# Closing tiles without state sums, a rearranged end and preamble, and half of the one-hots on GpSimd

### What does this kernel compute?

```python
z = x_flat @ ternary_quant(W_syn).T + b_syn            # [tokens, 1024]
topv, _ = jax.lax.top_k(z, k); thresh = topv[:, -1:]   # k = 102
hidden = jnp.where(z >= thresh, jax.nn.relu(z), 0.0)
...
# second block, attention: sums over j <= t in one sequence
ok = enz * einsum('bhtj,bhjm->bhtm', A, es)            # A = masked q k^T
qv = softmax(ok)
W2 = einsum('bhtm,bhjm->bhtj', qv * enz, es)           # masked
o = einsum('bhtj,bhjd->bhtd', W2, v)
o_g = o * rsqrt(mean(o * o) + EPS) * g_norm_weight * (g * sigmoid(g))
out = o_g.reshape(B, T, H * DV) @ Wo.T
# second block, feed-forward: w = lut[idx], idx of 0..15
h = silu(gate) * up
```

### What was edited?

- In tiles 7 and 15, the last of each sequence, the state products are not computed and not added; tile 7 is written out instead of being an iteration of the loop.
- `p_ok` is gone; who waited for it waits for `p_su`.
- In the two steps after the last tile, PE makes the output product of the last group ahead of the transposes of the group before, ACT squares it at once, and DVE makes the scale, cast and remainder in GpSimd's place.
- GpSimd makes the one-hots of steps 16, 18, ..., 34; DVE passes over them. GpSimd's `l0_parts(1)` comes after these and after the root.
- The high and low halves of the weights get semaphores of their own and other places.

```diff
+POOL_HOT = tuple(range(LUT, 2 * LUT + 4, 2))
...
+                last = min(first + SEQ_TILES - 1, TILES - 2)
+                with eng.Fori(first + 1, last) as i:
                     for g in range(GROUPS):
                         step(i, g)
-            for i in (TILES - 2, TILES - 1):
-                for g in range(GROUPS):
-                    step(i, g)
+                for i in range(last, first + SEQ_TILES):
+                    for g in range(GROUPS):
+                        step(i, g)
...
+        def closes(i):
+            return isinstance(i, int) and i % SEQ_TILES == SEQ_TILES - 1
+        def closed(i, g):
+            return closes(i) and g > 0 or isinstance(i, int) and g == 0 and i > 0 and closes(i - 1)
+        def after(i):
+            return isinstance(i, int) and i == TILES
...
 # PE, table
-                    pe.wait_ge(v_hot, m + 1)
+                    hot_ready(m)        # g_hot for a step of POOL_HOT, else v_hot
...
-            table(*range(LUT, 2 * LUT + 3))
+            table(*range(LUT, 2 * LUT + 2))
...
             mm(bank[:, 6, 0:32], ones_m, w_sq, True, True).then_inc(t_sq, 1)
+            table(2 * LUT + 2)
...
 # PE, scores
-                    ins.then_inc(p_ok, 1)
-                    for h in range(GH):
+                    for h in range(0 if closes(i) else GH):
                         ins = mm(bank[:, 4, 256 + h * M:256 + (h + 1) * M], qk[:, 512 + h * P:512 + (h + 1) * P], es[:, g % 2, h * M:(h + 1) * M], True, True)
                     ins.then_inc(p_su, 1)
...
+                if prv and after(i):
+                    unit(pe, v_w2, i, g - 1)
+                    for h in range(GH):
...
+                    ins.then_inc(p_o, 1)
+                if g == 0 and after(i):
+                    down()
...
-                if prv:
+                if prv and not closed(i, g):
                     for h in range(GH):
                         lo, q = (h % 2) * M, h // 2
                         ins = mm(bank[lo:lo + M, 5, q * P:(q + 1) * P], es[:, p1 % 2, h * M:(h + 1) * M], v_sb[:, p1 % 2, h * P:(h + 1) * P], True, True)
                     ins.then_inc(p_s2, 1)
...
 # ACT
-                copy(w_f16[:, 4 + (b + 1) % 4, 0, :], w_raw[b]).then_inc(c_hi, 1)
+                copy(w_f16[:, 4 + (b + 1) % 4, 0, :], w_raw[b]).then_inc(c_apart, 1)
...
+            w_high_apart(2)
             w_high(2)
-            w_high_apart(2)
+            w_high_apart(3)
...
+                if prv and after(i):
...
+                    copy(o_sb, bank[:, 6:8, 256:512]).then_inc(c_o, 1)
+                    squares(g - 1)
...
 # DVE
+                    if m in POOL_HOT:
+                        continue
...
-                if part == 0:
-                    w_low(2)
-                l0_top(1, range(2 * part, 2 * part + 2))
+                if part != 1:
+                    w_low(2 + part // 2)
+                if part != 2:
+                    l0_top(1, range(2 * part, 2 * part + 2))
+            l0_top(1, [4])
             l0_norm(0, 3)
-            w_low(3)
+            l0_top(1, [5])
...
+                if prv2 and after(i):
...
+                    tt(o, o, small[:, 5, :, None].to_broadcast([P, GH, P]), ALU.mult).then_inc(g_og, 1)
...
+                    dve.tensor_copy(og_part[:, 0, :], o_gated).then_inc(g_og, 1)
...
+                    tt(og_part[:, 1, :], o_gated, og_part[:, 0, :], ALU.subtract).then_inc(g_og, 1)
...
-                    if opens(i):
+                    if closes(i):
+                        dve.sem_inc(v_su, 1)
+                    elif opens(i):
...
-                    if opens(i) and g > 0:
+                    if closed(i, g):
+                        dve.sem_inc(v_s2, 1)
+                    elif opens(i) and g > 0:
...
 # GpSimd
-            l0_parts(1)
-
+            for m in POOL_HOT:
+                n, k = m // LUT, m % LUT
+                if k == 0:
+                    pool.wait_ge(c_idx, n + 1)
+                pool.wait_ge(t_hot, m - 1)
+                ts(hot[:, k % 2, 0:LUT_PARTS[n][1]], idx_b[n], float(k), None, ALU.is_equal).then_inc(g_hot, 1)
             pool.wait_ge(v_scale, 2)
             tt(w_root, w_sum, half_neg[:, 0:4], ALU.pow).then_inc(g_root, 1)
+            l0_parts(1)
...
+            w_low(2)
             l0_norm(0, 0)
             l0_norm(0, 1)
             l0_norm(0, 2)
-            w_low(2)
+            w_low(3)
```

More of the change, by code:

```diff
@@ L280, in build @@
         c_hi = sem("c_hi")
+        c_apart = sem("c_apart")
         v_scale = sem("v_scale")
@@ L304, in build @@
         v_hot = sem("v_hot")
+        g_hot = sem("g_hot")
         t_hot = sem("t_hot")
@@ L358, in build @@
         v_a = sem("v_a")
-        p_ok = sem("p_ok")
         p_su = sem("p_su")
@@ L397, in tiles @@
                     step(first, g)
-                with eng.Fori(first + 1, min(first + SEQ_TILES, TILES - 2)) as i:
+                last = min(first + SEQ_TILES - 1, TILES - 2)
+                with eng.Fori(first + 1, last) as i:
                     for g in range(GROUPS):
                         step(i, g)
-            for i in (TILES - 2, TILES - 1):
-                for g in range(GROUPS):
-                    step(i, g)
+                for i in range(last, first + SEQ_TILES):
+                    for g in range(GROUPS):
+                        step(i, g)
             step(TILES, 0)
@@ L581, in table, with hot_ready @@
             def table(*steps):
+                def hot_ready(m):
+                    if m in POOL_HOT:
+                        pe.wait_ge(g_hot, POOL_HOT.index(m) + 1)
+                    else:
+                        pe.wait_ge(v_hot, m + 1 - sum(p < m for p in POOL_HOT))
                 for m in steps:
@@ L699, in step, with down @@
                     ins.then_inc(p_esT, 1)
-                if g == 0 and has_before(i):
+                def down():
                     reached(pe, v_f, i, V_F, 0)
@@ L705, in step @@
                     ins.then_inc(p_down, 1)
+                if g == 0 and has_before(i) and not after(i):
+                    down()
                 if now:
@@ L776, in step @@
                     scores()
+                if prv and after(i):
+                    unit(pe, v_w2, i, g - 1)
+                    for h in range(GH):
+                        q, w = h // 2, slot(h) * P
+                        ins = mm(bank[:, 6 + h % 2, 256 + q * P:256 + (q + 1) * P], wm[:, w:w + P], v_sb[:, p1 % 2, h * P:(h + 1) * P], not state and q == 0, q == 1)
+                    ins.then_inc(p_o, 1)
+                if g == 0 and after(i):
+                    down()
                 if prv2:
@@ L790, in step @@
                     ins.then_inc(p_ogT, 1)
-                if prv:
+                if prv and not after(i):
                     unit(pe, v_w2, i, g - 1)
@@ L812, in step @@
                                      p2 == 0 and h == 0 and os == ws, p2 == GROUPS - 1 and h == GH - 1 and ws == 1)
+                            if prv and closed(i, g) and h == os == ws == 0:
+                                ins.then_inc(p_s2, 1)
                     ins.then_inc(p_wo, 1)
@@ L993, in w_high @@
                 if n == 1:
-                    act.wait_ge(v_hot, 2 * LUT)
+                    act.wait_ge(v_hot, 2 * LUT - sum(p < 2 * LUT for p in POOL_HOT))
+                    act.wait_ge(g_hot, sum(p < 2 * LUT for p in POOL_HOT))
                 elif n > 1:
@@ L1044, in _ @@
             l0_xT(0)
-            w_high_apart(3)
             def step(i, g):
@@ L1052, in step @@
                     unit(act, p_qkT, i, g)
-                    unit(act, p_ok, i, g - 1)
+                    unit(act, p_su, i, g - 1)
                     copy(qkT[:, 0:512], bank[:, 0, :]).then_inc(c_qkT, 1)
@@ L1067, in step, with squares @@
                     copy(csum[:, g * 256:(g + 1) * 256], bank[:, 3, 0:256]).then_inc(c_cs, 1)
[L1068 to L1073, removed]
+                def squares(n):
+                    unit(act, c_o, i, n, 1, 5)
+                    unit(act, g_r, i, n - 1, 1, 2)
                     for w in range(GH):
@@ L1076, in step @@
                                        accum_out=small[:, 4, w:w + 1]).then_inc(c_o, 1)
+                if prv2 and not (after(i) and g == 1):
+                    if now:
+                        unit(act, g_rope, i, g, 2, 2)
+                    squares(g - 2)
                 if g == 0 and now:
@@ L1093, in step @@
                     wo_high(3, 4)
+                if prv and after(i):
+                    unit(act, p_o, i, g - 1)
+                    unit(act, g_osg, i, g - 2)
+                    unit(act, c_o, i, g - 2, 5, 5)
+                    copy(o_sb, bank[:, 6:8, 256:512]).then_inc(c_o, 1)
+                    squares(g - 1)
                 if prv2:
@@ L1275, in one_hot @@
                     w = LUT_PARTS[n][1]
-                    if k == 0:
+                    if m in POOL_HOT:
+                        continue
+                    if k < 2:
```

(24 more changed lines are left out.)

### What did one profiled run look like?

One profiled execution on the slowest core, in us unless ns is written; L12 is line 12 of the kernel. 1 busy time (PEld: TensorE's weight loads), 2 busy tenths in 40 slices (PEclk: granted clock), 3 DMA queues, 4 the chain that ended last, 5 costly groups with the idle time before them and its releaser, 6 DMA issues.

```text
span 1405.7 us, 29969 instructions
## 1 busy us (share of the span) xinstructions
PE 1312.7 (93%) x10252; PEld 970.2 (69%) x10252; DVE 1224.5 (87%) x1836; ACT 653.1 (46%) x1916; POOL 793.5 (56%) x904
## 2 busy tenths in 40 slices
PE   5776579999999999999999999999999999999996
PEld 3332256777777777777777767777777777777775
DVE  7898898989898999999898999899999989896542
ACT  4356634444444444444444444444444444444452
POOL 3003656565656657565656565665756565656564
PEclk9899899999999999999999999999999999999998
DMA  9260000000000000000000000000000000000000
GB/s 313 86 213 1 8 1 9 1 13 0 7 4 4 7 4 7 4 7 0 11 0 11 1 13 1 6 8 4 7 4 7 0 11 0 7 1 5 2 5 5
DMA packets 20933, 28.09 MB, mean 20 GB/s; under 512 B 2854, under 2 KB 18906, under 8 KB 19852
## 3 DMA queue, kind: packets, MB, share of 16 engines
q1 hardware_dynamic: 20876, 27.36, 5.9%
HBM read 23.16 MB, written 4.19 MB: 19 GB/s over the span
## 4 chain that ended last, share of the span: by engine, by line
PE 69%; DVE 15%; issue 8%; POOL 5%; ACT 1%; DMA 0%; POOLq 0%; DVEq 0%; SPq 0%; ACTq 0%
PE bank L519 61%; PE bank L674 3%; DVE zbuf L1162 3%; DVE top L1165 2%; DVE arena L1434 2%; PE bank L788 1%; PE bank L693 1%; DVE arena L1280 1%; PE bank L542 1%; POOL arena L1717 1%; DVE norm L1194 1%; PE bank L698 1%; POOL norm L1608 1%; POOL norm L1610 1%; POOL arena L1720 1%
## 5 line engine op out<-in xcount | busy, mean ns | idle before, releaser
L874 ACT ACTIVATE arena<-bank 128x512 f32<-128x512 f32 (+3 forms) x400 | 230.4, 610 | 420.4 <-PE bank L788 319.0
L519 PE MATMUL bank<-arena 128*128 128x128 f32 (+3 forms) x3072 | 386.1, 284 | 2.4 <-DVE arena L1468 1.7
L519 PE MATMUL bank<-w_f,x_f 128*128 128x512 f16 x1536 | 357.7, 383 | 5.5 <-POOL w_f L1639 2.3
L519 PEld LDWEIGHTS bank<-arena 128*128 128x128 f32 (+2 forms) x3072 | 327.2, 182 | 32.2 <-issue 3.9
L519 PEld LDWEIGHTS bank<-w_f,x_f 128*128 128x128 f16 x1536 | 147.4, 99 | 167.8 <-ACT arena L874 6.9
L1165 DVE MAX8 top<-zbuf 128x8 f32<-128x1024 f32 x208 | 254.0, 1221 | 9.8 <-DVE zbuf L1162 0.7
L1162 DVE MATCH_REPLACE8 zbuf<-top,zbuf 128x1024 f32<-128x1024 f32 x192 | 232.1, 1209 | 0.2
L1702 POOL TENSOR_TENSOR arena<-arena 128x512 f32<-128x512 f32 x64 | 81.5, 1274 | 240.7 <-DVE arena L1434 239.2
L1473 DVE RECIPROCAL arena<-csum 128x256 f32<-128x256 f32 x64 | 111.3, 1739 | 0.0
L1103 ACT ACTIVATE arena<-arena,small 128x64 f32<-128x64 f32 x256 | 85.5, 336 | 41.9 <-DVE small L1525 41.9
L1710 POOL TENSOR_SCALAR arena<-arena 128x256 f32<-128x256 f32 x64 | 75.3, 1176 | 39.1 <-ACT arena L1115 36.5
(11 more groups left out here) (241 smaller groups left out, 2381.9 us busy)
## 6 DMA issues: line engine op xcount, KB each, us to landing
wo<-in_u SPq DMA_DIRECT2D x4, 512.0 KB, 5.4
x_in<-in_u SPq DMA_DIRECT2D x16, 128.0 KB, 2.0
w_f<-in_wqT SPq DMA_DIRECT2D x2, 1024.0 KB, 5.9
w_f<-in_wvT SPq DMA_DIRECT2D x2, 1024.0 KB, 9.9
arena<-in_wkT SPq DMA_DIRECT2D x2, 1024.0 KB, 4.8
xy_scratch<-wo SPq DMA_DIRECT2D x4, 512.0 KB, 10.4
wo<-in_woT SPq DMA_DIRECT2D x1, 2048.0 KB, 8.3
xy_in<-xy_scratch SPq DMA_DIRECT2D x16, 128.0 KB, 2.0
```

Source lines behind the costliest of these rows:

```text
L519: return pe.matmul(o, lhsT, rhs, start=start, stop=stop)
L874: return act.activation(o, i_, ACT.Copy, scale=scale)
```

### How fast was the old version?

| what | us |
|---|---|
| median of three runs | 1407.51 |
| profiled execution, its own time | 1407.44 |
| its span | 1405.7 |
| PE / DVE / ACT / GpSimd busy | 1312.7 / 1224.5 / 653.1 / 793.5 |
| 90 to 114 us (preamble): PE / DVE / GpSimd busy | 20.15 / 23.88 / 0.00 |
| 122 to 165 us (preamble): PE / DVE / GpSimd busy | 26.60 / 41.54 / 24.75 |
| 640 to 720 us (tiles): PE / DVE / GpSimd busy | 79.66 / 74.44 / 48.33 |
| 560 to 640 us (tiles): PE / DVE / GpSimd busy | 79.65 / 74.15 / 48.49 |
| 1330 to 1378 us (last tile): PE / DVE / GpSimd busy | 48.00 / 24.20 / 30.38 |
| 1378 to 1405 us (end): PE / DVE / GpSimd busy | 16.08 / 3.04 / 11.83 |

### What did the forecast say?

PE was taken to limit the steady stages, single waits the end, DVE the preamble. Terms 8 + 5.5 + 3 = 16.5 us, less 1.5 for GpSimd disturbing DVE, gave 15 us, 1392.5 us; range 1384 to 1412 us.

### Did it help?

Change in run time: +0.65%.

The changed kernel takes 1416.54 us (median of five, 1413.46 to 1418.2) against 1407.41 us: the ratio is 1.0065, with a 95% interval of 1.005 to 1.008. It is slower by 9 us. The loss lies in the preamble; the tiles and the end give part of it back. Points of time that both traces have show it: the second rope product on DVE (the tiles have begun), the additions that finish each tile (`x_in<-bank,scales,x`, 16 of them), and the transposes of the gated output in the last group of the last tile. In the looped tiles the addition carries a register step, and the last of these marks the end of the loops.

A forecast was written before the change was run, and what follows sets the result against it.

The forecast's parts named there:

- a GpSimd one-hot was sized at 1.64 us: Preamble: 1.64 us for 1,376 elements, from the cast's 0.61 us for 512; the one-hots on GpSimd counted as zero.
- the way to slower: Preamble: at 4.5 us a GpSimd one-hot, a pair takes 6.05 us, nine pairs lose 26 us; 1418 us; slower 0.24.
- the 1.6 us up to which the prediction called a GpSimd one-hot free: Preamble: a pair of steps needs the one-hot plus 1.55 us, so GpSimd one-hots up to 1.6 us cost nothing.
- The term for GpSimd disturbing DVE's one-hots: Preamble: 1.5 us in all, taken off the summed gain of 16.5 us.
- Closing tiles: Two closing tiles, eight groups: PE loses about 1.8 us a group, not all returns; 1.0 us a group, 8 us.
- The end: Closing chain: about 3 us from output product, copy and gating pass leaving, some 1.2 us twice from DVE; together 5.5.
- The rest of the preamble: Preamble: 2 us for the root, ahead of a transfer it waited behind, and 1 for the reordered low halves.

### Why was the prediction wrong?

**The main cause.** The ten one-hots on GpSimd cost some 20.5 us: with them back on DVE and all else kept, the kernel took 1394.0 us (ratio 0.992 to before), with them 1416.54 us (1.0065). The loss is in the preamble: the tiles begin 18.3 us later than before. Two mechanisms stand behind it, each shown alone. A DVE pass of the kind of a one-hot waits until a running GpSimd pass of 3.68 us is over: ten passes on GpSimd whose results nobody read made the kernel 21.4 us slower. And the buffer of the even steps goes from GpSimd (3.68 us) to PE (1.35 us, or 2.49 at the lower clock) and back, so a pair of steps takes 5.2 to 6.3 us instead of 3.18: with DVE's wait avoided by another form of its pass, this alone cost 9.4 us beside a control with the same slower form, and some 15 us beside the kernel with the fast one-hots all on DVE. Together they cost 20.5 us and not their sum; DVE is also spared ten one-hots, 4.2 us.

**The step that failed: a GpSimd one-hot was sized at 1.64 us, from a cast, and its term set to zero.** It measured 3.68 us. The cast (0.61 us for 512 elements) is another operation. The nearest row, GpSimd's only wide scalar operation at 1.07 us for 256 elements, would have given 5.8 us and was used only for the way to slower. The measured time lay between, and above the 1.6 us up to which the prediction called a GpSimd one-hot free. Its reason for that limit, that a pair of steps needs the one-hot plus 1.55 us for PE's six matmuls and signals, held: 3.68 + 1.55 is 5.2 us a pair. In the run where DVE's passes did not wait for GpSimd, a pair took 5.16 us with PE at full clock; with PE at the lower clock it took 6.3 us, which the sum left out. The Trainium skill, in "GPSIMD Engine Reference", section 4.1 (Engine selection), calls a one-input operation on this engine roughly line-rate. The trace does not agree for this operation: 3.68 us for 1,376 elements is 2.7 ns an element, where DVE's slower form, with a sum written as well, takes 1.57 us, 1.1 ns an element.

**The term for GpSimd disturbing DVE's one-hots was 1.5 us in all.** It was mis-sized: a single one-hot grew from 0.5 us to 3.6 us, twice that term, and nine passes in the changed kernel are stretched by 18.6 us together. The Trainium skill states the rule in "SBUF — State Buffer", section "Who interferes with whom": a DVE copy, cast or tensor_scalar in a mode that uses both of its ports, and a GpSimd pass, exclude each other for the whole instruction, and the tensor_scalar form that also writes its accumulator stays out of that. The runs agree in both parts: in the run with the unread passes each of the eight stretched DVE one-hots ended 0.37 to 0.41 us after GpSimd's, and the form with a sum took 1.57 to 1.59 us beside GpSimd and 1.56 to 1.58 without it.

**The way to slower was named, and came.** The prediction put a 4.5 us one-hot on GpSimd at 1418 us; the kernel took 1416.54. That the two are so close is luck: with the measured 3.68 us the same sum gives nine pairs of 2.05 us, 18.5 us, and 1411 us. Its mechanism was half of the truth, the hand-over; DVE's wait was the other half. Its chance was given as 0.24, and the range ended at 1412.

**Closing tiles: 8 us forecast, about 4 measured.** The forecast was 1.0 us for each of the eight groups of tiles 7 and 15. PE lost the work nearly as counted (about 1.8 us a group): 128 instructions less, and the group of its plain f32 matmuls fell from 386.1 to 372.8 us. The first closing tile with the loops around it became 1.7 us shorter, the stretch with the last one 2.3, and all the runs with this part of the change show the same within 0.4 us. No run puts this part alone to the test. In the last tile the forecast waits appeared and took about 1.2 us a group, where 0.8 was counted: PE stands before the transposes of the gated output for 0.38 to 0.75 us and before the projection for 0.17, and the chain of waits no longer stays on PE but goes through ACT's squares and five GpSimd passes. These are the pieces of one such group in the kernel after, without those under 0.1 us:

```profile
1385.06 1.16 ACT arena L1110 x8
1386.26 0.14 issue
1386.40 0.19 POOL small L1756
1386.68 1.04 POOL small L1758
...
1387.79 1.05 POOL arena L1763
1388.91 0.12 issue
1389.03 0.61 POOL og_part L1767
1389.72 1.16 POOL og_part L1769
1390.93 0.64 PE bank L822 x8
```

The last group went from 15.36 us (between its transposes and those of the group before) to 15.02 (1375.91 to 1390.93). What PE gave up was 1.7 us a group by the measured total (13.3 us in eight groups); what came back was about 0.5, half of the forecast.

**The end: 5.5 us forecast, 2.7 and 6.8 measured.** From the transposes of the last tile's last group to the last addition it became 2.7 us shorter in the profile of the kernel after, and 6.8 in that of the kernel without GpSimd's one-hots. Of five profiles with this same order at the end, four lie together, 7.4 to 7.5 us under before from the last tile's last rope product on, and only the kernel after's is apart, at 3.4. Scale, cast and remainder take 0.69, 0.43 and 0.69 us on DVE instead of 1.04, 0.61 and 1.15 on GpSimd, 1.0 us less each time where 1.2 were forecast, and the gating pass no longer stands behind the transposes. What sets the one profile apart goes with PE's clock, 0.54 over six microseconds in it and 1.00 in the kernel without GpSimd's one-hots (three groups of matmuls take 4.0 us more). The kernel before ended at a low clock as well, 0.63 over its last 13 us. The mechanism was right; the size depends on the execution.

**The rest of the preamble: 3 us forecast, 3.4 and 4.9 measured** in two profiles with the one-hots on DVE (the tiles begin at 168.9 and 167.4 us instead of 172.3), of which up to 2.96 are DVE's wait for the root. It was right in direction and a little too small.

### What carries over to other kernels?

Before work moves from DVE to GpSimd, time that very operation there, at its width and types; a cast or an add says little. Then ask what DVE runs in the meantime: if these are passes like the one-hot or the scalar pass over 256 elements here, each stands still until the GpSimd pass ends, and DVE's busy share hides it, so compare the duration of single passes. A buffer that alternates between a slow writer and a reader gives a period of both durations together, so a second engine helps only while writer plus reader fit into the old period.

### What did the runs show of the hardware?

- A comparison against a constant, bf16 to f16, takes GpSimd 3.68 us for 128x1376 and 4.08 us for 128x1536; DVE takes 0.50 and 0.55. On DVE with a sum written as well it takes 1.57 and 1.74.
- Passes of DVE beside it: its one-hot grew to as much as 3.60 us in the changed kernel and 4.00 us beside unread passes (4.29 for 1,536 elements), a scalar pass of 256 f32 elements from 0.40 to 3.59 us; MAX8 (1.22 and 1.23 us) and MATCH_REPLACE8 (1.20 and 1.21 us) did not change where they lay wholly inside a GpSimd pass. A GpSimd pass that started 0.05 us after a DVE one-hot took 4.45 us instead of 4.08.
- PE's granted clock in the window from 90 to 114 us was 1.00 before and 0.78 after, once PE waited 2.4 to 4.2 us between steps; three matmuls then took 1.35 us instead of 0.74. So in this stretch a wait ahead of PE was paid a second time in its own work.
